# Chunk sums stored in sequence, gathered by position, and mended once at the chunk borders

### Which function is being tuned?

```python
xn = _batchnorm(x, norm1_g, norm1_b)
msg = xn[edge_index[0]]
agg = jax.ops.segment_sum(msg, edge_index[1], num_segments=N)
deg = jax.ops.segment_sum(jnp.ones((E,), x.dtype), edge_index[1], num_segments=N)
agg = agg / jnp.maximum(deg, 1.0)[:, None]
conv_out = jax.nn.relu(agg @ W_conv + b_conv)
# + a random-feature attention on 32 rows, + x, batch norm, layer norm;
# then a layer of edge attention with segment softmax, and a layer norm
```

### Which lines change?

`agg_dram` gets one row for each row of each chunk. Sums are stored there as they stand, by SyncE, and no row is carried from chunk to chunk. Two more products of the degree count yield, for each node, the place and the chunk of its last edge (`spot`), and the node stage gathers by that. A node whose edges cross a chunk border has only its last chunk's part at its spot. So at the end row 64 of every chunk (`part`) is loaded, the parts of earlier chunks are added to the rows concerned in one matmul, and these rows are scattered back. Window buffers go from 6 to 3, and the loop runs 101 steps, not 102.

```diff
-    agg_dram = nc.dram_tensor("agg_dram", [NODES, D], F32, kind="Internal").ap()
+    agg_dram = nc.dram_tensor("agg_dram", [CHUNKS * P, D], F32, kind="Internal").ap()
-            RING, AHEAD, LAG = 6, 4, 3
+            RING, AHEAD, LAG = 6, 4, 2
...
-                        wait_before(sp, same_ready, s, RING)
+                        wait_before(sp, same_ready, s, 3)
...
+                    def store_agg(s):
+                        sp.wait_ge(agg_ready, s.n + 1)
+                        sp.dma_start(agg_dram[s.n * P:(s.n + 1) * P, :], at(agg, s)[:, :]).then_inc(at(agg_stored, s), 16)
...
-                        staged(CHUNKS, chunk(n), ((load_window, 3), (store_same, -1)))
+                        staged(CHUNKS, chunk(n), ((load_window, 3), (store_same, -1), (store_agg, -1)))
...
+                    wait_all(sp, agg_stored, CHUNKS, RING)
+                    sp.sem_inc(stores_done, 1)
+                    sp.dma_start(part, bass.AP(tensor=agg_dram.tensor, offset=HALF * D, ap=[[P * D, CHUNKS], [1, D]])).then_inc(part_loaded, 16)
...
-                    def scatter(s):
-                        if s.reaches(1):
-                            wait_landed(pool, scattered, s.before())
-                        pool.wait_ge(agg_ready, s.n + 1)
-                        pool.indirect_dma_start(out=agg_dram, ...)
...
-                        staged(CHUNKS, chunk(n), ((gather, AHEAD), (scatter, -2)))
-                    wait_all(pool, scattered, CHUNKS, RING)
+                        staged(CHUNKS, chunk(n), ((gather, AHEAD),))
+                    pool.wait_ge(stores_done, 1)
...
+                    pool.indirect_dma_start(out=mend, out_offset=None, in_=agg_dram, ...).then_inc(mend_got, 16)
+                    pool.wait_ge(part_loaded, 16)
+                    pool.wait_ge(mended, 1)
+                    pool.indirect_dma_start(out=agg_dram, ..., in_=mend, ...).then_inc(mend_stored, 16)
+                    pool.wait_ge(mend_stored, 16)
...
-                        dve.tensor_scalar(at(in_tile, s)[:, :], places[:, 0:TILES], tile_f[:, s.n:s.n + 1], None, ALU.is_equal).then_inc(digits_ready, 1)
+                        own = tile_f[:, s.n:s.n + 1]
+                        dve.tensor_scalar(at(in_tile, s)[:, 0, :], places[:, 0:TILES], own, None, ALU.is_equal)
+                        dve.tensor_scalar(at(in_tile, s)[:, 1, :], places[:, 0:TILES], own, last_place[:, s.n:s.n + 1], ALU.is_equal, ALU.mult)
+                        dve.tensor_scalar(at(in_tile, s)[:, 2, :], places[:, 0:TILES], own, last_chunk[:, s.n:s.n + 1], ALU.is_equal, ALU.mult).then_inc(digits_ready, 1)
...
+                    dve.wait_ge(mend_got, 16)
+                    dve.wait_ge(open_summed, 1)
+                    dve.tensor_tensor(mend, mend, bank[4][0:CHUNKS, :], ALU.add).then_inc(mended, 1)
...
-                    def carry(s):
-                        if s.n == CHUNKS - 1:
-                            return
-                        act.wait_ge(summed, s.n + 1)
-                        wait_landed(act, gathered, s.ahead(1))
-                        act.activation(xg[s.ahead(1).slot][0:1, :], at(sums, s)[HALF:HALF + 1, :], ACT.Copy).then_inc(carried, 1)
-
                     def evacuate(s):
-                        if s.reaches(3):
-                            wait_landed(act, scattered, s.ahead(-3))
+                        wait_landed_before(act, agg_stored, s)
...
-                        staged(CHUNKS, chunk(n), ((carry, 0), (evacuate, 0)))
+                        staged(CHUNKS, chunk(n), ((evacuate, 0),))
...
-                        if s.reaches(1):
-                            pe.wait_ge(carried, s.n)
                         pe.matmul(at(sums, s)[:, :], same[s.slot][:, :], xg[s.slot][:, :], start=True, stop=True).then_inc(summed, 1)
...
+                    pe.wait_ge(part_loaded, 16)
+                    pe.wait_ge(degree_step, 5)
+                    pe.matmul(bank[4][0:CHUNKS, :], earlier[:, :], part, start=True, stop=True).then_inc(open_summed, 1)
```

More of the change, by code:

```diff
@@ L289, in gnn_program @@
             places_int, places = sb("places_int", [P, P], I32), sb("places", [P, P])
-            nodes_int, nodes = sb("nodes_int", [P, TILES], I32), sb("nodes", [P, TILES])
-            lone_f = sb("lone_f", [P, TILES])
+            lone_f, spot = sb("lone_f", [P, TILES]), sb("spot", [P, TILES])
+            is_last, last_place, last_chunk = sb("is_last", [P, CHUNKS]), sb("last_place", [P, CHUNKS]), sb("last_chunk", [P, CHUNKS])
+            place_int, place_col = sb("place_int", [P, 2], I32), sb("place_col", [P, 2])
+            chunks_int, chunk_row = sb("chunks_int", [P, CHUNKS], I32), sb("chunk_row", [P, CHUNKS])
+            first_dst = sb("first_dst", [P, CHUNKS])
+            goes_on = sb("goes_on", [P, CHUNKS])
+            earlier = sb("earlier", [CHUNKS, CHUNKS])
+            mend_f, mend_index = sb("mend_f", [CHUNKS, 1]), sb("mend_index", [CHUNKS, 1], I32)
+            part_loaded, mend_got, mended, mend_stored, stores_done, mend_step, mend_made, firsts_ready, mend_cleared = (sem(n) for n in (
+                "part_loaded", "mend_got", "mended", "mend_stored", "stores_done", "mend_step", "mend_made", "firsts_ready", "mend_cleared"))
+            open_summed = sem("open_summed")
             edges_loaded, padded, windowed, folded_stored = sem("edges_loaded"), sem("padded"), sem("windowed"), sem("folded_stored")
@@ L295, in gnn_program @@
             apart_ready, apart_stored, places_ready = sem("apart_ready"), sem("apart_stored"), sem("places_ready")
-            window = [sb(f"window{i}", [P, P]) for i in range(RING)]
+            window = [sb(f"window{i}", [P, P]) for i in range(3)]
             same = [sb(f"same{i}", [P, P]) for i in range(RING)]
@@ L301, in gnn_program @@
             in_place = [sb(f"in_place{i}", [P, P], BF16) for i in range(3)]
[L302 to L306, removed]
+            in_tile = [sb(f"in_tile{i}", [P, 3, TILES], BF16) for i in range(3)]
+            gathered, same_stored, window_loaded = sems("gathered", RING), sems("same_stored", RING), sems("window_loaded", 3)
+            agg_stored = sems("agg_stored", 3)
+            rows_cleared, same_ready, digits_ready, summed, counted, agg_ready, degree_step = (
+                sem(n) for n in ("rows_cleared", "same_ready", "digits_ready", "summed", "counted", "agg_ready", "degree_step"))
             sums = [bank[5], bank[6]]
-            degree_ps = bank[7][:, 0:TILES]
+            degree_ps = bank[7][:, 0:3 * TILES].rearrange("p (i t) -> p i t", i=3)
             xs = [sb(f"xs{i}", [P, D]) for i in range(X_RING)]
@@ L336, in gnn_program @@
             pT = sb("pT", [P, NF])
-            rowform = {n: sb(f"row_{n}", [R, D]) for n in "qk"}
             colform = {n: sb(f"col_{n}", [P, KC, R]) for n in "qk"}
@@ L341, in gnn_program @@
             squares = sb("squares", [P, 2 * D])
+            part, mend = squares[0:CHUNKS, 0:D], squares[0:CHUNKS, D:2 * D]
             sq = {n: squares[0:R, i * D:(i + 1) * D] for i, n in enumerate("qk")}
+            rowform = sq
             diag = {n: sb(f"diag_{n}", [R, HEADS]) for n in "qk"}
@@ L385, in load_window @@
                     def load_window(s):
-                        wait_before(sp, same_ready, s, RING)
-                        sp.dma_start(window[s.slot][:, :], window_on_all(s)).then_inc(window_loaded[s.slot], 16)
+                        wait_before(sp, same_ready, s, 3)
+                        sp.dma_start(at(window, s)[:, :], window_on_all(s)).then_inc(at(window_loaded, s), 16)
                     def store_same(s):
@@ L448, in _ @@
                     wait_all(sp, same_stored, CHUNKS, RING)
+                    wait_all(sp, agg_stored, CHUNKS, RING)
+                    sp.sem_inc(stores_done, 1)
+                    sp.dma_start(part, bass.AP(tensor=agg_dram.tensor, offset=HALF * D, ap=[[P * D, CHUNKS], [1, D]])).then_inc(part_loaded, 16)
+                    sp.wait_ge(part_loaded, 16)
                 @block.gpsimd
@@ L461, in _ @@
                     pool.iota(places_int[:, :], pattern=[[1, P]], base=0, channel_multiplier=0).then_inc(counters, 1)
-                    pool.iota(nodes_int[:, :], pattern=[[P, TILES]], base=0, channel_multiplier=1).then_inc(counters, 1)
+                    pool.iota(place_int[:, :], pattern=[[0, 2]], base=0, channel_multiplier=1).then_inc(counters, 1)
+                    pool.iota(chunks_int[:, :], pattern=[[1, CHUNKS]], base=0, channel_multiplier=0).then_inc(counters, 1)
                     pool.memset(v_one[:, :, DH:DH + 1], 1.0).then_inc(f_one, 1)
@@ L470, in gather @@
                                                 bounds_check=limit, oob_is_err=False).then_inc(gathered[s.slot], 16)
-                    def scatter(s):
-                        if s.reaches(1):
-                            wait_landed(pool, scattered, s.before())
-                        pool.wait_ge(agg_ready, s.n + 1)
```

(83 more changed lines are left out.)

### What does the profiler show before the change?

The page is one execution under the profiler, slowest core; times in us unless marked ns, Lnnn a source line. Parts: engine busy times, 40 slices in busy tenths (PEclk is TensorE's granted clock), DMA queues, the critical chain, the costliest instruction groups (busy, mean ns, idle before and its releaser), DMA issues. The chain is left out here.

```text
span 2056.3 us, 28690 instructions
## 1 busy us (share of the span) xinstructions
PE 1739.2 (85%) x7225; PEld 1215.6 (59%) x7225; DVE 1536.8 (75%) x3386; ACT 911.2 (44%) x2164; POOL 954.6 (46%) x946
## 2 busy tenths in 40 slices
PE   3584475539999995999999999999929999999994
PEld 1141131207777764888888888888716666666663
DVE  4455455317888886888888888888779999999992
ACT  2434444314444441222222222222216888888885
POOL 3455555434333312344434344343335766667662
PEclk9856556659999997999999999999959999999997
DMA  7777667436566634555555555555356788888761
GB/s 223 247 218 229 196 213 210 142 114 201 208 210 204 209 125 153 214 204 202 212 205 213 206 205 207 211 207 211 154 194 220 266 267 267 265 264 272 261 221 50
DMA packets 211500, 426.91 MB, mean 208 GB/s; under 512 B 28032, under 2 KB 67463, under 8 KB 211431
## 3 DMA queue, kind: packets, MB, share of 16 engines
q1 hardware_dynamic: 152838, 236.67, 34.1%
q0 software_dynamic: 58592, 189.50, 27.5%
HBM read 257.50 MB, written 181.47 MB: 213 GB/s over the span
## 5 line engine op out<-in xcount | busy, mean ns | idle before, releaser
L798 PE MATMUL bank<-gather_xg,gather_same 128*128 128x512 f32 x198 | 185.7, 1037 | 170.9 <-ACT gather_xg L739 138.6
L1225 ACT ACTIVATE qkv_x<-qkv_z,qkv_nmr,qkv_rstd 128x512 f32<-128x512 f32 (+1 forms) x79 | 64.4, 816 | 433.1 <-DVE qkv_nmr L1288 433.1
L798 PEld LDWEIGHTS bank<-gather_xg,gather_same 128*128 128x128 f32 x198 | 46.0, 289 | 247.8 <-issue 221.7
L1167 POOL TENSOR_TENSOR qkv_rstd<-qkv_veps,qkv_minus_half 128x1 f32<-128x1 f32 (+1 forms) x79 | 43.5, 550 | 318.5 <-DVE qkv_veps L1283 318.5
L945 POOL DMA_INDIRECT node_ag<-agg_dram,convolve_node_index x79 | 101.9, 1290 | 190.5 <-ACT node_mean_row L959 173.3
L476 POOL DMA_INDIRECT agg_dram<-gather_agg,kept_edge_index x99 | 108.8, 1099 | 152.8 <-DMA agg_dram<-gather_agg,kept_edge_index 146.7
L1433 POOL DMA_INDIRECT out_dram<-attend_res,kept_edge_index x99 | 103.2, 1042 | 114.8 <-ACT attend_res L1623 80.7
L573 DVE TENSOR_TENSOR gather_x_sq_sum<-gather_x_sq_sum,gather_xsq 128x512 f32<-128x512 f32 (+1 forms) x79 | 54.6, 691 | 131.1 <-ACT gather_xsq L753 131.0
L745 ACT ACTIVATE gather_agg<-bank 128x512 f32<-128x512 f32 x99 | 59.1, 597 | 188.2 <-DMA agg_dram<-gather_agg,kept_edge_index 187.9
L468 POOL DMA_INDIRECT gather_xg<-in_x,kept_edge_index x99 | 114.5, 1156 | 49.6 <-issue 28.6
L1415 POOL DMA_INDIRECT attend_kve<-kv_dram,kept_edge_index x99 | 102.0, 1030 | 50.6 <-issue 27.4
(11 more groups left out here) (254 smaller groups left out, 4872.1 us busy)
## 6 DMA issues: line engine op xcount, KB each, us to landing
kv_dram<-qkv_kvo SPq DMA_DIRECT2D x78, 512.0 KB, 2.6
gather_xs<-in_x SPq DMA_DIRECT2D x78, 256.0 KB, 3.2
node_xt<-in_x SPq DMA_DIRECT2D x78, 256.0 KB
y_dram<-node_y SPq DMA_DIRECT2D x78, 256.0 KB, 2.0
qkv_yb<-y_dram SPq DMA_DIRECT2D x78, 256.0 KB
qkv_xc<-in_x SPq DMA_DIRECT2D x78, 256.0 KB, 3.4
qx_dram<-qkv_xb SPq DMA_DIRECT2D x78, 256.0 KB, 2.0
qx_dram<-qkv_qo SPq DMA_DIRECT2D x78, 256.0 KB
```

Source lines behind the costliest of these rows:

```text
L798: pe.matmul(at(sums, s)[:, :], same[s.slot][:, :], xg[s.slot][:, :], start=True, stop=True).then_inc(summed, 1)
```

### How fast was the old version?

| | us |
|---|---|
| median of three runs (2053.41 to 2059.2) | 2056.47 |
| profiled execution, its own time | 2058.12 |
| its span | 2056.3 |
| first and last eviction of sums | 30.9 and 436.4 |
| first gather of the node stage | 458.31 |
| one compare into `in_tile`, VectorE | 0.26 |

### What was predicted before the run?

With both serial loops gone, transfers at 265 GB/s were to bound the first stage: 358 us, 47 us less than 405.5; a few more from the small attention, tail nearly even, gave 2002 us from 2056, range 1955 to 2030.

### What happened to the run time?

Faster: a run takes 5.4% less time than it did.

The changed kernel takes 1947.47 us (median; 1940.33 to 1951.01), against 2055.47 us for the kernel before beside it: a ratio of 0.9461, interval 0.9433 to 0.9488, or 108 us. The forecast was 2002 us with a range of 1955 to 2030: the direction held, and the gain was twice the 54 us forecast.

A forecast was written before the change was run, and what follows sets the result against it.

The forecast's parts named there:

- scatters that waited for each other: First stage: each indirect store waits for the one before to land, 3.7 us in the median; ScalarE stood 179.8 us, GpSimd 132.8 us.
- The second loop: First stage: each total waits for the carried row of the total before; TensorE stood 128.9 us behind that copy.
- two loops set the beat: First stage: serial stores and the carried row set 4.14 us per chunk; the change removes both.
- the rate of the transfers: First stage: transfers are what remains, 196 to 247 GB/s before, taken at the last stage's 265 GB/s afterwards.
- the forecast's own sum: First stage loop at 265 GB/s: 79 x 3.46 + 20 x 2.47 + 36 = 358 us, 47 us less than before.
- the small attention's waits: First stage, small attention chain: fewer serial waits give back a few more us.
- No engine is near its limit: First stage: VectorE shows 3 to 5 tenths; two more compares of about 0.26 us per chunk leave it below the new beat.
- The tail: End of first stage, nearly even: three serial stores, about 10 us, against four trips of 2 to 4 us.
- The reverse case: SyncE's queue: sums behind loads, late windows, beat stays 4.1 us, mending and compares give 2070 us; slower 0.04.

### Why the direction was right and the size wrong

**The main cause: scatters that waited for each other.** In the kernel before, GpSimd issued each scatter of sums only when the one before had landed, 3.7 us after its issue in the median, and a chunk could not be quicker than one such trip: the beat, the time from one chunk to the next, was 4.14 us. Taking out that wait alone, and nothing else, brings the time from 2061.6 to 1986.6 us, 75 of the 108 us of the change. The forecast named this wait first among two, and rightly read the removal as a gain. The Trainium skill, in "DMA: Bandwidth & Descriptors", section "Anatomy of one DMA — SWDGE (gpsimd) path", puts a fixed cost of about 2 us on each such transfer, most of it the confirmation that the data have landed. This trace agrees in kind: a scatter of at most 256 KB landed after 2.6 us at the least and 3.7 us in the median.

**The second loop was no bound of its own, then became one.** The forecast said that two loops set the beat, the scatters and the row carried from one total (the matmul that sums a chunk) to the next, because TensorE stood 128.9 us behind that row. With the row alone left out the kernel takes 2057.5 us, 4 us less: those waits were spare time inside the slower loop. Once the scatters are free, the row matters: leaving it out as well brings 1986.6 to 1967.0 us, and putting it back into the changed kernel brings the ratio to the kernel before from 0.9461 to 0.9625, some 34 us. With the row back the loop was measured at 2.8 us where TensorE's granted clock is 0.50 of full speed, below the beat of 3.0 us; the trace shows that it cannot catch up there after an interruption, such as the small attention's matmuls, up to 7.09 us at a time, while free totals follow each other within about 2 us. At the full clock the same loop ran at 1.87 us, so what the row costs depends on the clock as well. Both are read from the trace, and no run isolates them.

**The step that failed: the rate of the transfers.** The forecast took about 265 GB/s as what the transfers can hold, because the last stage runs at that rate, and got 358 us for the loop, 47 us less than the 405.5 us of before. The changed kernel moves 324 GB/s from 50 to 200 us, and its loop takes 293.6 us, 111.9 us less. 265 GB/s was what the last stage asks for, not what the transfers can give: from 1650 to 1900 us of the kernel before they ran at 267 GB/s with the DMA engines busy for a share of only 0.82 (the last two figures of the line are share and GB/s), while TensorE was busy for 243.27 of the 250 us:

```profile
1650.00:1900.00 250.00, 243.27 (x1110) 166.41 (x1108) 239.99 (x657) 210.26 (x706) 171.32 (x169) 1.00 0.82 267
```

Rate divided by share is the better estimate, and the profile of before held it twice: 267 / 0.82 = 326 GB/s here, and 232 GB/s at a share of 0.74 from 50 to 200 us, which makes 313 GB/s. With 324 GB/s the forecast's own sum (896 KB in 79 chunks, 640 KB in 20, 9.4 MB of weights) comes to 79 x 2.83 + 20 x 2.02 + 29 = 293 us. That it agrees so well is luck: the mean from 32 to 324 us is 302 GB/s, which moves 88 MB where the sum has 95 MB, and the transfers are not the only limit. The few us more that the forecast took for the small attention's waits (from 2009 to 2002 us) have no run of their own.

**"No engine is near its limit" was wrong for VectorE.** The forecast read that off its busy share before the change, 3 to 5 tenths, while the beat was 4.14 us. The same work with two more compares per chunk, in a beat of 3.0 us, nearly fills it: of 150 us it is busy for 122.6 and waits 27.0, of which 20.8 for window loads. Storing half the rows, 12.8 MB less, moved the ratio from 0.9461 to 0.9389, some 15 us, and not the 40 us that the transfers alone would give; the transfers fell to a share of 0.90 and VectorE was busy for 127.5 us. So the transfers are not the bound by themselves. That VectorE is the other part is read from the trace; SyncE's queue, which issues the window loads and stood 41.1 of the 150 us waiting for ScalarE's squares, is a rival that no run tests.

**What the forecast did not price: GpSimd's issuing.** With both waits left out, the one between scatters and the one for the carried row, and the scatter still on GpSimd the kernel takes 1967.0 us, ratio 0.9537, and with six buffers of evicted sums in place of three 1965.8 us. GpSimd then issues a gather and a scatter per chunk, about 1.55 us each with the gap, and with six buffers waits only 7.3 of 150 us for another engine. The direct store on SyncE takes one of the two away; in the traces the loop is 27 us shorter, of which 9 us go back in a longer tail. The move to a direct store on SyncE is thus the smallest of the three parts of the gain, some 16 us by the ratios (0.9537 - 0.9461 of 2056 us); that it pays through GpSimd's issuing is read from the trace. The Trainium skill, in "DMA: Bandwidth & Descriptors", section "Issuing engine by pattern", sends simple loads and stores to SyncE and calls that path generally faster. These runs agree for issuing time, 0.43 us of SyncE's queue for one store against about 1.25 us of GpSimd; the landing of the store was not shorter (5.1 us in the changed kernel, 5.0 us for the scatter with both waits left out).

**The tail came out as forecast.** It was called nearly even: mending costs 25.4 us from the last eviction to the next stage's first gather, against 21.9 us. Measured against a kernel whose scatters do not wait for each other, which needs 16.6 us, mending costs 9 us.

**The reverse case did not come.** The way to be slower was that stores queue behind loads on SyncE and windows come late. Windows do come late, and VectorE waits 20.8 of 150 us for them, but inside a beat that is 1.14 us shorter.

### What carries over to other kernels?

Before giving a wait a price, ask which loop it stands in: of two serial loops the slower one hides the other's waits, and taking out the quicker one first is worth next to nothing, while taking out both is worth more than the sum (4 us and 75 us alone, 95 us together). When a loop is freed, work out the next limit from the busy share per unit of work at the new beat, for every engine and for issuing too, and take the transfers' limit from bytes divided by their busy share, not from the highest rate that some other stage happens to reach. Here it also paid to take a transfer that need not be indirect off the engine that issues the others.

### What did the runs show of the hardware that was not expected?

- One core's transfers held 324 GB/s over 150 us at a share of 0.96, with rows of 2 KB and smaller ones mixed in; the last stage's 265 GB/s, at a share of 0.82, is no ceiling.
- Two indirect transfers per chunk nearly fill GpSimd: about 1.25 us each to issue and 0.3 us before each next, 136 of 150 us together (112.60 + 23.4) with six buffers.
- With up to three stores in flight each lands later (3.7 us before, 4.4 us with the wait between scatters left out, 5.0 us with the carried row left out as well, 5.1 us in the changed kernel), and the loop is quicker all the same.
- TensorE's mean granted clock from 50 to 200 us was 0.66 before, 0.80 after and 0.68 with the carried row put back. One half of a total's matmul is 1061 ns in the median before and 697 ns after. What this clock alone gave was not tried.
- With the carried row put back the clock stood at 1.2 GHz (0.50) from 100 to 140 us and at 2.4 GHz (1.00) from 141 to 147 us, right behind 3.3 us of the small attention's matmuls without a gap; behind 7.09 us of its other matmuls, at 238 us, it still stood at 0.50.
